# GNN layer on one core: iteration 0's destination rows are computed from loaded columns of x instead of read back from a stored table, and prologue and end are reordered

## The diff under test

- Iteration 0's window: `xw` takes 64 columns of the transposed x per group, straight from the input; TensorE multiplies them by W1[128:256] into `pna`, and VectorE adds b1 and writes `win`. The windows of iteration 1 on still come from the stored table.
- Loads: `w1d` and b1 go ahead of the last chunk of x; the edge loads of iteration 0 wait for the fourth chunk; the ten weight loads move from ScalarE's queue to the sync queue, behind the stores of the tables.
- ScalarE makes iteration 0's transposed one-hots before it reads the flag, and the second bf16 part in iteration 0 behind the last silu.
- TensorE takes `first_rows` and `first_products` of a group together and turns the rows of the third and fourth group in between.
- VectorE makes all four one-hots of iteration 0 ahead, does the first subtraction of the table split in two halves, the second one in iteration 1 (j = 1), and `node_ids` behind the row copies.
- End: the last block's gate sum and shift stand ahead of the wait for the second root, its moments ahead of those of the block before; two roots on GpSimd change places; the last group's sums are copied ahead of a tanh.

```diff
...
@@ -204,6 +206,7 @@
         pna = ps("pna", [P, 512])
         pflag = pagg[1]
         pfold = pnx
+        pxw = pna
         psrcb = pna[:, KEPT:KEPT + NQ * P // 2]
 
         px = [pnx, pre[0]]
@@ -232,7 +235,12 @@
         psrc_out = sem("psrc_out")
         pdst_out = sem("pdst_out")
         prep = sem("prep")
-        PREP = 22
+        PREP = 21
+        BASE_COL = 14
+        ids_ready = sem("ids_ready")
+        xw_in = sem("xw_in")
+        xw_mm = sem("xw_mm")
+        xw_ready = sem("xw_ready")
         bad_ready = sem("bad_ready")
         bad_mm = sem("bad_mm")
         flag_ready = sem("flag_ready")
@@ -409,8 +417,13 @@
             for c in range(NCH):
                 lo, hi = c * XCH * P, min((c + 1) * XCH, NB) * P
                 sp.dma_start(xT_all[:, lo:hi], xT[:, lo:hi]).then_inc(xT_in[c], 16)
-            sp.dma_start(w1d[:, :], W1[D:2 * D, :]).then_inc(w1d_in, 16)
-            sp.dma_start(b1_bc[:, :], b1.to_broadcast([P, D])).then_inc(b1_in, 16)
+                if c == NCH - 2:
+                    sp.dma_start(w1d[:, :], W1[D:2 * D, :]).then_inc(w1d_in, 16)
+                    sp.dma_start(b1_bc[:, :], b1.to_broadcast([P, D])).then_inc(b1_in, 16)
+            sp.wait_ge(tab_in, 48)
+            for j in range(NG):
+                base = load_base(sp, 0, j)
+                sp.dma_start(xw[:, j, :], xT[:, bass.ds(base, WIN)]).then_inc(xw_in, 16)
             sp.dma_start(win[0:DE, :, :], W1[2 * D:2 * D + DE, :].rearrange("k (a n) -> k a n", a=1)
                          .to_broadcast([DE, NG, D])).then_inc(win_in, 16)
 
@@ -422,6 +435,13 @@
                                  pst[:, t, lo:hi, :]).then_inc(sent, 16)
             sp.wait_ge(src16_ready, 1)
             sp.dma_start(src16_d, src16[:, :]).then_inc(src16_out, 16)
+            for dst_ap, src_ap in ((wx[:, 0:D], Wg[0:D, :]), (wx[:, D:2 * D], Wt[0:D, :]),
+                                   (wa[:, 0:D], Wg[D:2 * D, :]), (wa[:, D:2 * D], Wt[D:2 * D, :]),
+                                   (vec[0:1, 2 * D:3 * D], bg), (vec[0:1, 3 * D:4 * D], bt),
+                                   (w2T[:, :], W2T), (b2c[:, :], b2)):
+                sp.dma_start(dst_ap, src_ap).then_inc(wgt_in, 16)
+            sp.dma_start(gamma_bc[:, :], gamma.to_broadcast([P, D])).then_inc(bc_in, 16)
+            sp.dma_start(beta_bc[:, :], beta.to_broadcast([P, D])).then_inc(bc_in, 16)
 
             def load_sources(i):
 
@@ -440,15 +460,16 @@
                              x[bass.ds(b * P, P), :]).then_inc(sent, 16)
 
             def body(i):
+                if first(i):
+                    return
                 for j in range(NG):
-                    if not first(i):
-                        sp.wait_ge(pre_done[j], i)
+                    sp.wait_ge(pre_done[j], i)
                     if j == 0 and is_picked(i, PICKED[0]):
                         load_sources(i)
                     base = load_base(sp, i, j)
-                    if not first(i) and not (isinstance(i, int) and i == 1 and j < AHEAD):
+                    if not (isinstance(i, int) and i == 1 and j < AHEAD):
                         load_edges(sp, i, j)
-                    if first(i) and j == 0:
+                    if isinstance(i, int) and i == 1 and j == 0:
                         sp.wait_ge(pdst_out, 16 * len(STORES))
                     sp.dma_start(win[DE:P, j, :], pdst_d[bass.ds(base, WIN), :]).then_inc(window_in[j], 16)
                     if j == 1 and closed(i, 1) is not None:
@@ -529,10 +550,10 @@
                 root(0, rstd[:, :])
                 pool.wait_ge(chain[0], CLOSING_1 + AT_RSTD + 1)
                 root(1, rstd_pair[:, :])
+                pool.wait_ge(chain[1], AT_RSTD + 1)
+                root(3, rstd_end[:, :])
                 pool.wait_ge(chain[0], CLOSING_1 + CHAIN - ROOT + 1)
                 root(2, rstd_out[:, :])
-                pool.wait_ge(chain[1], AT_RSTD + 1)
-                root(3, rstd_end[:, :])
                 pool.wait_ge(chain[1], CHAIN - ROOT + 1)
                 root(4, rstd_one[:, :])
             with pool.Else():
@@ -566,21 +587,12 @@
             nc.scalar.activation(idx[:, :, :], src_i[:, TILES:2 * TILES].rearrange("p (j c) -> p j c", c=GT),
                                  ACT.Copy).then_inc(idx_ready, 1)
 
-            for j in range(NG):
-                load_edges(act, 0, j)
             nc.scalar.activation(aggcnt[:, 0, :].rearrange("p (b f) -> p b f", f=P),
                                  ones[:, :].rearrange("p (a f) -> p a f", a=1).to_broadcast([P, NB, P]),
                                  ACT.Copy, scale=0.0).then_inc(zero_ready, 1)
-
-            def load_weights():
-
-                for dst_ap, src_ap in ((wx[:, 0:D], Wg[0:D, :]), (wx[:, D:2 * D], Wt[0:D, :]),
-                                       (wa[:, 0:D], Wg[D:2 * D, :]), (wa[:, D:2 * D], Wt[D:2 * D, :]),
-                                       (vec[0:1, 2 * D:3 * D], bg), (vec[0:1, 3 * D:4 * D], bt),
-                                       (w2T[:, :], W2T), (b2c[:, :], b2)):
-                    act.dma_start(dst_ap, src_ap).then_inc(wgt_in, 16)
-                act.dma_start(gamma_bc[:, :], gamma.to_broadcast([P, D])).then_inc(bc_in, 16)
-                act.dma_start(beta_bc[:, :], beta.to_broadcast([P, D])).then_inc(bc_in, 16)
+            act.wait_ge(xT_in[EDGES_AT], 16)
+            for j in range(NG):
+                load_edges(act, 0, j)
 
             def halve():
 
...
@@ -681,6 +690,7 @@
                         stage_copy(*in_turn(closed(i)))
                         stage_xg(*in_turn(closed(i)))
                         silu(i, j)
+                        keep_sums(i, j)
                         stage_tanh(*in_turn(LAST - 1))
                         break
                     if j == 0 and near(i, j, 3) and not first(near(i, j, 3)[0]):
@@ -692,6 +702,8 @@
                     silu(i, j)
                     if first(i) and j == NG - 1:
                         next_idx(1, 0)
+                        act.wait_ge(rest_ready, 2)
+                        nc.scalar.activation(parts[:, 1, :, :], rest, ACT.Copy).then_inc(part_ready[1], 1)
                     if j == 0 and closed(i, 1) is not None:
                         stage_xg(*in_turn(closed(i, 1)))
                     if j > 0 and near(i, j, 3) and not first(near(i, j, 3)[0]):
@@ -704,22 +716,20 @@
                     if isinstance(i, int) and i == 2 and j == 1:
                         place_bias()
 
+            act.wait_ge(prep, BASE_COL)
+            for j in range(NG):
+                onehot_T(0, j)
+            act.wait_ge(flag_ready, 1)
+            bad_v = act.value_load(flag[0:1, 0:1], min_val=0, max_val=3 * P)
             with act.If(bad_v == 0):
                 act.wait_ge(psrc_sb, NCH)
                 nc.scalar.activation(parts[:, 0, :, :], pst[:, 0, :, :], ACT.Copy).then_inc(part_ready[0], 1)
-                for j in range(NG):
-                    onehot_T(0, j)
-                load_weights()
-                act.wait_ge(rest_ready, 1)
-                nc.scalar.activation(parts[:, 1, :, :], rest, ACT.Copy).then_inc(part_ready[1], 1)
                 run_iterations(act, body, {1: halve, 2: keep_fold})
-                keep_sums(FINAL, NG - 1)
                 act.wait_ge(added, ITERS * NG)
                 stage_copy(*ENDING)
                 stage_xg(*ENDING)
                 stage_tanh(*ENDING)
             with act.Else():
-                load_weights()
                 halve()
                 keep_fold()
                 place_bias()
@@ -773,6 +783,12 @@
                                          start=True, stop=True)
                     nc.tensor.matmul(pflag[0:1, 0:1], lhsT=bad[:, 3:4], rhs=ones[:, 0:1],
                                      start=True, stop=True).then_inc(bad_mm, 1)
+                    pe.wait_ge(w1d_in, 16)
+                    pe.wait_ge(xw_in, 16 * NG)
+                    for j in range(NG):
+                        mm = nc.tensor.matmul(pxw[DE:P, j * D:(j + 1) * D], lhsT=xw[:, j, :], rhs=w1d[:, :],
+                                              start=True, stop=True)
+                    mm.then_inc(xw_mm, 1)
 
             def fold():
 
@@ -814,7 +830,7 @@
 
             def pre_products(i, j):
 
-                pe.wait_ge(window_in[j], i * 16 + 16)
+                pe.wait_ge(window_in[j], i * 16)
                 pe.wait_ge(ohT_ready, i * NG + (j + 1))
                 if not first(i):
                     pe.wait_ge(h_ready, i * NG + (j + 1 - NG))
@@ -844,6 +860,8 @@
             def turn_rows(j):
 
                 pe.wait_ge(gath_in[j], 16 * GT)
+                if turned[j % len(turned)] is pxw and j < len(turned):
+                    pe.wait_ge(xw_ready, 1)
                 if j >= len(turned):
                     pe.wait_ge(rowsT_ready, j + 1 - len(turned))
                 for c in range(GT):
@@ -861,7 +879,8 @@
 
             def first_products(j):
 
-                pe.wait_ge(window_in[j], 16)
```

(90 more changed lines are left out.)

## What the kernel has to compute

```python
h_src, h_dst = x[src], x[dst]
messages = silu(concat([h_src, h_dst, edge_attr]) @ W1 + b1) @ W2 + b2
agg   = segment_sum(messages, dst, 3125)
count = segment_sum(ones, dst, 3125)
agg   = agg / clip(count, 1.0)[:, None]
gate_in = concat([x, agg])
gate = sigmoid(gate_in @ Wg + bg)
trans = tanh(gate_in @ Wt + bt)
upd  = gate * x + (1 - gate) * trans
ref  = layernorm(upd) * gamma + beta
out  = layernorm(x + ref)
```

## Where the time went without the edit

| | |
|---|---|
| time, median of 3 | 499.73 us |
| the profiled execution: time, span | 497.02 us, 495.2 us |
| its mean granted clock | 0.977 |
| TensorE matmul busy | 459.9 us (93%) |
| VectorE busy | 393.1 us (79%) |
| GpSimd busy | 356.4 us (72%) |
| GpSimd gathers from `psrc` | 354, 945 ns median, 103.6 us of pauses listed as issue |
| ScalarE busy | 305.6 us (62%) |
| chain that ended last | PE 87%, DMA 4%, DVE 3% |

### Profiler output for the unedited kernel

How to read it: one execution, slowest core, us unless ns; L and a number is a source line. 1 busy time by engine, 2 the same in 40 slices (tenths; PEclk the granted TensorE clock), 3 DMA queues, 4 the chain that set the end, 5 groups by cost and what they waited for, 6 DMA issues and landing times.

```text
span 495.2 us, 18817 instructions
## 1 busy us (share of the span) xinstructions
PE 459.9 (93%) x5757; PEld 411.2 (83%) x5757; DVE 393.1 (79%) x1267; ACT 305.6 (62%) x829; POOL 356.4 (72%) x381
## 2 busy tenths in 40 slices
PE   5868899999999999999999999999999999999860
PEld 4766798998998889989899988989988998898730
DVE  8773666978888888888888888888888888888674
ACT  2546866657666666665766666665666666657730
POOL 5775777777777777777777777777777777777721
PEclk9999899999999999999999999999999999999985
DMA  7965644544454455454544535545544554645410
GB/s 217 314 196 146 167 107 127 153 120 140 139 139 127 121 143 143 120 154 122 141 131 136 141 110 151 135 129 146 126 133 129 141 145 115 160 118 140 127 25 15
DMA packets 60841, 67.94 MB, mean 137 GB/s; under 512 B 13334, under 2 KB 40813, under 8 KB 60813
## 3 DMA queue, kind: packets, MB, share of 16 engines
q1 hardware_dynamic: 43565, 39.91, 27.5%
q0 software_dynamic: 11840, 24.27, 19.7%
q10 hardware_dynamic: 5408, 3.42, 2.4%
HBM read 62.66 MB, written 4.89 MB: 136 GB/s over the span
## 4 chain that ended last, share of the span: by engine, by line
PE 87%; DMA 4%; DVE 3%; issue 2%; SPq 2%; ACT 1%; POOL 0%; DVEq 0%; POOLq 0%; ACTq 0%
PE pre L839 39%; PE pre L822 22%; PE pagg L879 12%; PE pagg L888 4%; PE pnx L794 3%; PE pagg L882 3%; DMA w1d<-in_W 2%; PE pna L812 2%; PE pre L867 1%; DMA src_d<-src 1%; PE pre L762 1%; SPq L411 1%; DMA lhs<-in_efT 1%; PE pnx L801 1%; DMA win<-pdst_d 1%
## 5 line engine op out<-in xcount | busy, mean ns | idle before, releaser
L515 POOL DMA_INDIRECT gath<-psrc_d,idx x354 | 336.4, 950 | 112.4 <-issue 103.6
L839 PE MATMUL pre<-parts,pick 128*128 128x128 bf16 x3450 | 207.6, 219 | 0.0
L839 PEld LDWEIGHTS pre<-parts,pick 128*128 128x128 bf16 x3450 | 201.3, 99 | 3.2
L668 ACT ACTIVATE h<-pre 128x512 f32<-128x512 f32 x104 | 61.7, 593 | 93.9 <-DVE pre L1208 72.7
L822 PE MATMUL pre<-win,lhs 128*128 128x128 f32 x800 | 116.4, 289 | 1.9 <-issue 1.8
L1217 DVE TENSOR_TENSOR pick<-pna,node_ids 128x640 bf16<-128x640 uint16 x230 | 99.7, 483 | 5.1 <-ACT pna L660 2.5
L822 PEld LDWEIGHTS pre<-win,lhs 128*128 128x128 f32 x800 | 97.6, 192 | 7.4 <-issue 3.0
L631 ACT ACTIVATE lhs<-dstb,base_col 64x512 f32<-64x512 int32 x104 | 73.4, 706 | 1.3 <-DMA lhs<-in_efT 0.7
L879 PE MATMUL pagg<-h,onehot 128*64 128x128 f32 x832 | 68.9, 286 | 5.0 <-issue 2.5
L1208 DVE TENSOR_TENSOR pre<-pre,gath 128x512 f32<-128x512 f32 x100 | 63.3, 633 | 12.4 <-issue 7.5
L634 ACT ACTIVATE lhs<-lhs 64x512 f32<-64x512 f32 x104 | 65.2, 627 | 3.3
(11 more groups left out here) (150 smaller groups left out, 383.7 us busy)
## 6 DMA issues: line engine op xcount, KB each, us to landing
dstb<-in_dst_flat SPq DMA_DIRECT2D x100, 128.0 KB
lhs<-in_efT SPq DMA_DIRECT2D x100, 128.0 KB
gath<-psrc_d,idx POOLq DMA_INDIRECT x354
win<-pdst_d SPq DMA_DIRECT2D x104, 32.0 KB
xT_blk<-in_xT SPq DMA_DIRECT2D x25, 64.0 KB, 2.2
x_all<-in_x SPq DMA_DIRECT2D x25, 64.0 KB, 2.0
xT_all<-in_xT SPq DMA_DIRECT2D x6, 256.0 KB, 7.6
srcb<-src_d SPq DMA_DIRECT2D x23, 64.0 KB
```

Source lines behind the costliest of these rows:

```text
L515: nc.gpsimd.indirect_dma_start(out=gath[:, j, c, :], out_offset=None, in_=psrc_d, in_offset=bass.IndirectOffsetOnAxis(ap=idx[:, j, c:c + 1 ...
L668: nc.scalar.activation(h[:, j, :, :], pre[j][:, :].rearrange("p (c f) -> p c f", f=D), ACT.Silu).then_inc(h_ready, 1)
L839: mm = nc.tensor.matmul(pre[j][:, PC * D:(PC + 1) * D], lhsT=pick[PICKED.index(j)][:, b, :], rhs=parts[:, k, b, :], start=False, stop=(b = ...
```

## Timing with the edit

Run time went up by 1.1%.

The kernel takes 504.06 us (median of 4 runs, 503.31 to 505.17) against 498.42 us for the kernel before, run beside it four times: ratio 1.0107, 95% interval 1.0075 to 1.0139. It is slower by 5.6 us; 494.4 us was forecast. The profiled executions differ by more, 502.8 against 495.2 us of span, because the one of before (497.02 us) was among the quick ones of its kernel and the one of after (505.17 us) the longest of its four.

What follows compares the result with a forecast made beforehand. TensorE's second products, released by the window read-back, and GpSimd's back-to-back gathers were taken to set the pace. Prologue 3.8 us plus end 1.5 us made 5.3 us, so 494.4 us, range 490.5 to 498.5.

Steps and rivals of the forecast that it cites:

- Iteration 0 ends 4 to 7 us earlier on TensorE: Prologue: without store and read-back, second products follow their row products and VectorE's third split leaves; iteration 0 ends 4-7 us earlier.
- The gathers' stall of 3.72 us in iteration 1 shrinks to 0.30 us: GpSimd's wait before 49.52 for VectorE to add iteration 1's first rows shrinks to the usual 0.30, worth 3.4 us.
- The prologue gives 3.8 us: Gathers gain 3.4 us from the shrunken stall and some tenths from an earlier first gather; counted as 3.8 us.
- the pace that the forecast had named: GpSimd issues gathers one behind another at about 1.25 us apiece: 0.94 busy, 0.30 idle.
- The end gives 1.5 us: Last block's gate sum ahead of the root's wait, tanh under that root: difference starts 1.8 us earlier, 1.5 counted.
- The other side: Split delays iteration 1's row sums, sync queue its windows; 2 us lost, end's gain lost: 500.2 us; over 1% slower 0.05.

## Afterwards

### Why the prediction was wrong

494.4 us was forecast, in a range of 490.5 to 498.5, and 504.06 us was measured.

**The main cause: TensorE waits for the new loads in front of the second table.** The change loads 64 columns of the transposed x for each group of iteration 0. Their place in x comes from a table of bases, and the sync queue waits for that table and two others on one semaphore. VectorE, which waits for the same three, goes on at 9.69 us; the loads are issued from 10.64 us on, and TensorE has the last of them at 19.66 us. Their four products were put ahead of the products of the second table, whose inputs were there, so TensorE stood idle for 4.08 us. The second table's first products started at 21.53 us instead of 17.08, and its last rows were written from 29.04 us on instead of 22.74: 6.3 us late. The first gather from the stored table, which also waits for TensorE's next step, came at 30.89 us instead of 25.44. With these products put behind the second table, and nothing else touched, the kernel took 498.67 us, the time of the kernel before (ratio 0.9985, 0.9963 to 1.0007). As the change came the ratio is 1.0107, so the order of these products alone cost 1.22%, or 6.1 us (by the two intervals, give or take 2 us).

In this execution the idle stretch cost more than its length, for the clock fell with it. TensorE's granted clock was 0.50, the lower of its two levels (1.2 against 2.4 GHz), in the stretch behind the wait, and the sixteen products that take 2.05 us took 3.78, 1.73 us more. The windows view of the kernel after (stretch, its length, busy time and instructions of each engine, granted clock, share and rate of the DMA engines):

```profile
15.50:19.60 4.10, 0.08 (x3) 0.00 (x0) 1.58 (x5) 3.32 (x7) 3.07 (x4) 0.88 0.96 285
19.60:25.30 5.70, 5.64 (x25) 5.34 (x26) 0.69 (x1) 5.07 (x7) 3.77 (x4) 0.50 0.94 290
25.30:30.00 4.70, 4.70 (x43) 4.63 (x41) 3.69 (x7) 0.00 (x0) 0.00 (x0) 0.99 0.48 132
```

The Trainium skill says in "TensorE: Matmul & The Clock Gate", section "What's actually happening", that the clock gate throttles TensorE by default, and activity releases it. The trace agrees: the clock was 0.50 behind the stretch in which TensorE worked 0.08 us of 4.10, and 0.99 behind the one in which it worked 5.64 us of 5.70. The same page of the Trainium skill, section "Step-by-step: what each phase is for", says that matmuls stay in program order and only weight loads are pulled ahead. The trace agrees: no product of the second table ran in the 4.08 us.

The wait is not the only thing that can bring the clock down here. With the end alone changed, and so with the old prologue, one profiled execution had the granted clock at 0.50 from 16.00 to 22.40 us behind waits of at most 1.51 us; the second table's last rows were written from 25.52 us on, and the first picked product, with which iteration 2 shows in the trace, started at 63.6 us. Against that execution the change is 3.5 us late at the table and 4.7 us at the first picked product, not 6.3 and 8.0. So the distances read from single traces are good to about 3 us, and how the 6.1 us of the medians divide into the wait and the clock is not shown.

**The second cause: table work moved from iteration 0 into iteration 1.** ScalarE's cast of the second bf16 part (2.85 us at 49.63) now stood in front of the transposed one-hot of iteration 1's third group, and TensorE waited 3.48 us for it; the products behind the wait ran at half clock again (2.05 us for eight, not 1.13; granted clock 0.50 from 54.08 to 62.00 us). VectorE's 4.31 us split stood between the second and third row sums, which started 7.34 us apart, against 5.67 us in the kernel before. With the cast alone put early in iteration 0 the kernel took 501.86 us (ratio 1.0053, 1.0026 to 1.0081), with the split back in iteration 0 as well 498.46 us (0.9991, 0.9967 to 1.0015). Against the 1.0107 of the change these two are worth 1.16%, or 5.8 us. All three repairs together took 493.85 us (0.9896, 0.9870 to 0.9922), 2.11% or 10.5 us less than the change as it came; apart they sum to 11.9 us, so they add up within their uncertainty.

Point by point:

- *Iteration 0 ends 4 to 7 us earlier on TensorE: wrong.* It ended 2.5 us later (its first sums at 42.94 us against 40.43). The step that failed: the forecast let iteration 0 begin as it did before, said nothing of the second table, and gave the new loads and their place in TensorE's order no price at all; they held up the second table for 4.08 us. The mechanism itself was there: behind the table the new order made good 3.8 of the 6.3 us, and with the three repairs the sums started at 36.71 us, 3.7 us earlier.
- *The gathers' stall of 3.72 us in iteration 1 shrinks to 0.30 us: wrong for this kernel.* The stall for the first row sum shrank to 1.14 us, but two others came, 1.55 us for the second sum and 3.63 us for the third, behind the split: 6.3 us together, and the gathers had started 5.4 us late. With the three repairs one stall of 1.88 us was left. With the weight loads moved off the sync queue as well it was gone, and the last gather was issued at 469.03 us, 3.5 us earlier than in the kernel before (472.52 us): about the 3.4 us that the forecast counted.
- *The prologue gives 3.8 us: wrong by sign, and too much even when repaired.* At the first picked product the change was 8.0 us late. With the three repairs the whole gain was 1.04% of the time, of which the end alone makes 0.59%; 0.45%, about 2.2 us (give or take 1.8, an estimate from the two intervals), is left for prologue and loop together. That 493.85 us lies near the forecast of 494.4 is luck: the end gave more and the prologue less. The store and read-back had not left the path but moved on to iteration 1, where TensorE waited 2.06 us for the first window. With the weight loads taken off the sync queue that wait went and the picked products started 1.9 us earlier; the kernel took 493.03 us (0.9876, 0.9843 to 0.9910), which leaves 0.65%, about 3.2 us (give or take 2.1), for prologue and loop. That is near the 3.8 us forecast, but the step of 0.8 us from 493.85 is not clear of the noise. The loop went at 17.5 us an iteration, which is 14 gathers at 1.25 us: the pace that the forecast had named.
- *The end gives 1.5 us: right in kind, short in size.* In the trace it gave 1.9 us. The end alone on the kernel before gave 2.76 us (497.08 against 499.84; ratio 0.9941, 0.9916 to 0.9966). It hid part of the loss: if the two simply add, the prologue and the loop of the change cost 1.07% + 0.59% = 1.66%, or 8.3 us, and 5.6 us of it showed.
- *The other side: 500.2 us, by the split ahead of the third row sum and the extra loads on the sync queue; slower by over 1% had a chance of 0.05.* The split did hold up the third row sum. But I counted 2 us for the whole, left ScalarE's cast out although it stands in the same diff, and did not see the wait ahead of the second table. That chance was far too low for a change that touches every engine's order in the prologue.

Open: the split's place changed the loop, not the start of iteration 2. With the cast early, moving only the split left the first picked product where it was (62.7 and 63.4 us), but the loop to the last one took 399.1 us instead of 401.8. In the stretch that differs most the gathers are longer, and GpSimd does not wait longer for another engine: from 160 to 282 us the pauses between gathers were 0.30 us with and without the late split, but 17 of 97 gathers took 1.00 us or more with it, against 2 of 97 (mean 0.96 and 0.94 us). Why the gathers take longer is not shown. Nor was the new window timed by itself: the window computed from x, the order of the loads around it and TensorE's new order in iteration 0 were never timed apart.

### What to carry to other kernels

When a change puts a new load in front of an engine that works in order, price the load's whole path (what its address waits for, the queue, the landing) and see what stands behind the product that waits for it; putting that product behind work that is ready cost one moved block here and gave back about 6 us. Work moved out of one busy stretch is not gone: look at which wait it ends in the stretch that gets it. And when an engine issues back to back through the loop, as the gathers here, find its pace first, for a prologue can gain at the end only what that engine gains too.

### What the runs showed of the hardware that I had not expected

- One prologue, two executions: with the end alone changed, the mean granted clock from 15 to 25 us was 0.66, and the picked products started at 63.6 us; in the profiled execution of the kernel before it was 1.00, and they started at 60.3 us. So a single profile of such a kernel places the loop only to about 3 us, and what was gained ahead of it is better read from the medians.
- The same loop ran at two paces after edits that touched only what came before it: with the split late seven iterations in a row took 17.73 to 17.77 us, and with cast and split early the same seven took 17.44 to 17.54 us. The pauses between the gathers were the same (0.30 us); single gathers were longer (17 of 97 at 1.00 us or more, against 2 of 97).
